# Expert tokens gathered one step ahead, into two buffers, in a two-layer transformer kernel

**Trace summary.** The page is one execution under the profiler, slowest core; times in us unless marked ns, Lnnn a source line. Parts: engine busy times, 40 slices in busy tenths (PEclk is TensorE's granted clock), DMA queues, the critical chain, the costliest instruction groups (busy, mean ns, idle before and its releaser), DMA issues. The chain is left out here.

```text
span 1423.9 us, 22391 instructions
## 1 busy us (share of the span) xinstructions
PE 1238.0 (87%) x7632; PEld 918.6 (65%) x7632; DVE 908.7 (64%) x1517; ACT 662.0 (46%) x1391; POOL 704.6 (49%) x701
## 2 busy tenths in 40 slices
PE   3968859999999999999999989989975879788785
PEld 3746747776677777777777767667753455555552
DVE  5488955564555566555788886677655755657454
ACT  2332324443544544544444445656524637474552
POOL 1335744544544454454566667666833615243234
PEclk9878789999999999999999999999987879889796
DMA  7000011211311121121013113323310000000001
GB/s 240 1 1 1 2 54 52 99 50 50 100 48 49 55 94 65 56 78 52 26 38 126 39 36 64 41 27 68 41 23 0 1 0 1 1 1 1 0 2 59
DMA packets 27790, 62.04 MB, mean 44 GB/s; under 512 B 5585, under 2 KB 12242, under 8 KB 27314
## 3 DMA queue, kind: packets, MB, share of 16 engines
q1 hardware_dynamic: 18690, 38.58, 8.1%
q0 software_dynamic: 7712, 20.98, 7.0%
q10 hardware_dynamic: 1296, 1.36, 0.3%
HBM read 52.51 MB, written 8.39 MB: 43 GB/s over the span
## 5 line engine op out<-in xcount | busy, mean ns | idle before, releaser
L517 POOL TENSOR_SCALAR pr<-pr,rl 128x128 f32<-128x128 f32 (+3 forms) x256 | 220.7, 874 | 2.4 <-DVE rl L980 1.6
L651 ACT ACTIVATE pr<-ps,nmax 128x128 f32<-128x128 f32 (+3 forms) x256 | 132.0, 524 | 151.8 <-DVE nmax L965 138.1
L510 POOL TENSOR_TENSOR qs<-qs,rope_q 128x512 f32<-128x512 f32 x64 | 82.8, 1294 | 232.4 <-ACT qs L664 232.4
L1460 PE MATMUL ps<-kr,qr 128*128 128x128 f32 (+3 forms) x512 | 181.3, 477 | 0.0
L1517 PE MATMUL ps<-pT,vt 128*128 128x512 f32 (+3 forms) x512 | 160.7, 457 | 12.4 <-DVE pT L1008 10.5
L1517 PEld LDWEIGHTS ps<-pT,vt 128*128 128x128 f32 x512 | 99.0, 200 | 72.6 <-issue 38.5
L1446 PE MATMUL ps<-wo,ctxT 128*128 128x256 f32 x512 | 129.9, 399 | 10.8 <-DVE acc L943 10.2
L965 DVE TENSOR_REDUCE nmax<-ps 128x1 f32<-128x128 f32 (+3 forms) x256 | 114.6, 485 | 38.7 <-PE ps L1461 33.2
L577 POOL TENSOR_SCALAR_AFFINE_SELECT sq<-sq 128x512 f32<-128x512 f32 (+1 forms) x48 | 51.4, 1071 | 176.1 <-ACT sq L719 176.1
L975 DVE TENSOR_TENSOR qr<-ps,rope_q 128x512 f32<-128x512 f32 x64 | 44.1, 689 | 134.1 <-PE ps L1308 59.9
L684 ACT COPY ctxT<-ps 128x512 f32<-128x512 f32 x64 | 37.5, 585 | 197.1 <-PE ps L1517 197.1
(11 more groups left out here) (225 smaller groups left out, 3013.6 us busy)
## 6 DMA issues: line engine op xcount, KB each, us to landing
wgu<-in_wgu SPq DMA_DIRECT2D x32, 384.0 KB, 3.3
wraw<-in_wqkv SPq DMA_DIRECT2D x9, 768.0 KB, 4.5
wdn<-in_wdn SPq DMA_DIRECT2D x32, 192.0 KB, 3.3
expert_rows<-eo POOLq DMA_DIRECT2D x32, 128.0 KB, 3.0
acc<-in_x SPq DMA_DIRECT2D x4, 512.0 KB, 5.9
xn_rows<-xn SPq DMA_DIRECT2D x4, 512.0 KB, 3.4
wo<-in_wo SPq DMA_DIRECT2D x8, 256.0 KB, 2.6
grow<-expert_rows,slot POOLq DMA_INDIRECT x96, 3.8
```

The costliest lines, as they stand in the source:

```text
L510: nc.gpsimd.tensor_tensor(t[:], t[:], table[:, 1, :], ALU.mult).then_inc(crossed, 1)
L517: nc.gpsimd.tensor_scalar(row, row, rl[:, qb:qb + 1], 1.0, ALU.mult, ALU.mult).then_inc(norm_rdy, 1)
L651: nc.scalar.activation(pr[(j - 1) % 2][:, c:c + n], ps[:, 3 * 512 + c:3 * 512 + c + n], ACT.Exp, bias=nmax[:, qb:qb + 1], accum_out=lsum[: ...
L1460: mm(ps[:, 3 * 512 + c:3 * 512 + c + n], qr[:, qb * P:(qb + 1) * P], kr[:, 0:n], start=True, stop=False)
```

**Timings so far.**

| | before |
|---|---|
| median of 3 runs | 1427.93 us |
| profiled execution, its own time | 1425.56 us |
| its span | 1423.9 us |
| TensorE busy (matmul) | 1238.0 us, 87% |
| VectorE busy | 908.7 us, 64% |
| GpSimd busy | 704.6 us, 49% |
| ScalarE busy | 662.0 us, 46% |
| mean granted TensorE clock | 0.92 of full speed |
| TensorE busy from 205 to 690 us | 468.38 of 485 us |

**Reference program.**

```python
x = x + attn0(xn, Wq, Wk, Wv, Wo) + moe(xn, ...)          # 16 heads of 128, causal, rope
def moe(x, ...):                                          # T = 2048 tokens, E = 64, K = 6, CAP = 64
    ...
    buf_tok = jnp.full((E, CAP), T, jnp.int32).at[sorted_e, pos].set(sorted_tok, mode='drop')
    ...
    xp = jnp.concatenate([xf, jnp.zeros((1, h), x.dtype)], axis=0)
    gx = xp[buf_tok]                                      # the gather: 64 tokens of each expert
    gu = jnp.einsum('ech,ehi->eci', gx, gate_up_proj)
    g, u = jnp.split(gu, 2, axis=-1)
    hid = jax.nn.silu(g) * u
    eo = jnp.einsum('eci,eih->ech', hid, down_proj) * buf_w[..., None]
    routed = jnp.zeros((T + 1, h), x.dtype).at[buf_tok.reshape(-1)].add(eo.reshape(-1, h))[:T]
    ...
```

**Patch.** The index tile gets one column more, set to 0, for a gather past the last pair. `ids_now`, `gx` and its semaphore exist twice. Pair 0 is gathered ahead of the loop, and step q gathers pair q + 1 into the other buffer, at the same place in GpSimd's order. The step's transposes on TensorE wait for the semaphore of their own buffer. One gather more is issued in all (33), and the first gather of the combining stage waits for it.

```diff
-        ids = sb("ids", [P, EPAIRS], U32)
+        ids = sb("ids", [P, EPAIRS + 1], U32)
...
-        ids_now = sb("ids_now", [P, 1], U32)
-        gx = sb("gx", [P, D])
+        ids_now = [sb(f"ids_now{n}", [P, 1], U32) for n in range(2)]
+        gx = [sb(f"gx{n}", [P, D]) for n in range(2)]
...
-            def gather_tokens(q):
+            def gather_tokens(q, u):
                 settle(pool)
-                chain.then(nc.gpsimd.tensor_copy(ids_now[:], ids[:, bass.ds(q, 1)]))
+                chain.then(nc.gpsimd.tensor_copy(ids_now[u][:], ids[:, bass.ds(q, 1)]))
                 settle(pool)
-                nc.gpsimd.indirect_dma_start(gx[:], None, xn_dram, bass.IndirectOffsetOnAxis(ap=ids_now[:], axis=0)).then_inc(gx_ld, 16)
+                nc.gpsimd.indirect_dma_start(gx[u][:], None, xn_dram, bass.IndirectOffsetOnAxis(ap=ids_now[u][:], axis=0)).then_inc(gx_ld[u], 16)
...
                 if g == GATHER_FROM:
                     pool.wait_ge(eo_st, EO_STORED)
+                    pool.wait_ge(gx_ld[0], 16 * (EPAIRS // 2 + 1))
...
                 if experts:
-                    gather_tokens(g - PER * EXPERTS_AT)
+                    gather_tokens(g - PER * EXPERTS_AT + 1, (j + 1) % 2)
...
             pool.wait_ge(att_ld, 48)
+            nc.gpsimd.memset(ids[:, EPAIRS:EPAIRS + 1], 0)
...
             pool.wait_ge(zero_st, 16)
+            gather_tokens(0, 0)
             chain.loop(EXPERTS_AT, SHARED_AT, PER, lambda i: iteration(i, experts=True))
...
-                v.tensor_tensor(ids[:], idf[:], occ[:], ALU.add).then_inc(ids_rdy, 1)
+                v.tensor_tensor(ids[:, 0:EPAIRS], idf[:], occ[:], ALU.add).then_inc(ids_rdy, 1)
...
-            def turn_tokens(q):
-                pe.wait_ge(gx_ld, 16 * (q + 1))
+            def turn_tokens(q, u, loads):
+                pe.wait_ge(gx_ld[u], 16 * loads)
                 pe.wait_ge(bank6_free, q + 1)
                 for kc in range(KC):
-                    last = mm(bank(6, kc * P, (kc + 1) * P), gx[:, kc * P:(kc + 1) * P], ident[:], is_transpose=True, start=True, stop=True)
+                    last = mm(bank(6, kc * P, (kc + 1) * P), gx[u][:, kc * P:(kc + 1) * P], ident[:], is_transpose=True, start=True, stop=True)
...
                     if experts:
-                        turn_tokens(q)
+                        turn_tokens(q, u, PER // 2 * (i - EXPERTS_AT) + j // 2 + 1)
```

More of the change, by code:

```diff
@@ L329, in build @@
         mask_rdy, pos_ps, pos_rdy, onehot_rdy, onehot_used, ids_rdy = (sem(n) for n in ("mask_rdy", "pos_ps", "pos_rdy", "onehot_rdy", "onehot_used", "ids_rdy"))
-        gx_ld, gxT_ps, gxT_rdy = sem("gx_ld"), sem("gxT_ps"), sem("gxT_rdy")
+        gx_ld = [sem(f"gx_ld{n}") for n in range(2)]
+        gxT_ps, gxT_rdy = sem("gxT_ps"), sem("gxT_rdy")
         wexp_ld = [sem(f"wexp_ld{n}") for n in range(2)]
```

**Estimate beforehand.** TensorE was taken to set the expert stage's pace: 31 times 0.3 us is 9.3 us, plus 4.7 us makes 14, 13 without three steps' share, 11 taken as kept. Forecast 1417 us, range 1409 to 1426.

**Effect.** The edit saved 1.2% of the run time.

The changed kernel took 1406.47 us (median of 4 runs, 1401.88 to 1409.66); the kernel before, with one more run beside it, 1425.54 us (4 runs). The ratio is 0.9883, 95% interval 0.9839 to 0.9927: 0.7 to 1.6% faster, at best estimate 1.2%, 17 to 19 us. The profiled execution took 1409.66 us with a span of 1408.0 us.

The account below looks back on a forecast made before the run.

Parts of the forecast that it names:

- The longest waits: Four windows of the expert stage: gather waits of 2.3, 2.1, 0.8 and 0.7 us, exceeding 0.3 by 4.7 us together.
- The wait of an ordinary step: Token transposes in steps 2 to 32: TensorE waits 0.3 us for the gather, 31 times, 9.3 us in all.
- The three turns of the loop: Three steps where VectorE's copy of turned tokens holds TensorE 2.0 to 2.3 us; they will not pass their 0.3 on.
- The first pair: Start of the expert stage: keeps its 13 us wait, since its gather starts at the same point; second gather delays GpSimd 2 us.
- The way to the other side: Expert steps: ScalarE's and VectorE's chains end just behind TensorE, wait only moves, 1427 to 1436 us; within 0.5% 0.30, slower 0.06.

**Why the prediction named the cause and sized it too small.**

**The cause was right.** The prediction said that TensorE sets the pace of the expert stage and waits in 31 steps for a gather that lands about 0.3 us after the last projection matmul. Measured: the waits for the gather, 8.5 us in the profile, are all gone, TensorE is busy for 14.49 of 14.49 us in a step, and no other wait took their place in these steps. With two token buffers but each gather in its own step, the steps stayed at 15.0 and 14.2 us. With the gather left alone and TensorE's transposes moved behind other work, the pair of steps fell to 28.31 us, as with the change (28.32), and the kernel took 1409.96 us.

**The size was wrong, and two terms of the sum failed.** Forecast: 1417 us, 11 us less, range 1409 to 1426. Measured: 1406.47 us, 19 us less than 1425.54; timed again, ratio 0.988, 17 us. The baseline explains about 2 us of the distance to the forecast, 1427.93 us in the first three runs and 1425.5 to 1426.0 us in the larger sets. The steps are counted from one pair's transposes to the next pair's: 31 in all, of which 27 are neither the first nor a turn of the loop. By the forecast 28 ordinary waits gave 8.4 us and the longest ones 2.7 us more; in the two profiles of the kernels before and after the 27 steps gave 10.7 and 6.9 us, and the first step another 0.9 us, 0.6 of it by the granted clock (0.83 before, 0.85 after).

- *The longest waits were worth 2.7 us more than ordinary ones by the forecast (4.7 us, less 2 us that might only move), and were worth 6.9 us.* None moved: the four (2.25, 2.07, 0.8 and 0.7 us) stood in the steps in which other loads fill the DMA engines, and a lead of a whole step hid them fully, as these steps too are 14.49 us long now. Start to start they made their steps 5.4 us longer than their like. The longest cost more than itself: in the next step the granted clock was 0.89 on average, part of it at 1.2 GHz, and that step took 15.71 instead of 14.25 us. This price of the clock, 1.5 us, had no term in the sum.
- *The wait of an ordinary step was taken as 0.3 us, and costs 0.4 us.* The 0.3 us is the gap between the starts of two matmuls. After a stall the token weights start to load together with their transpose and not 0.24 us ahead of it, and the matmuls behind lose another 0.15 us (in 15 of the 27 steps) or 0.06 us (in the other 12) until the usual pace is back, by their starts in the profiles. Ordinary steps fell from 14.9 and 14.2 us to 14.49 and 13.84 us. The sum closes to 0.3 us: over 27 steps the gaps shrank by 13.3 us, the losses behind them by 3.1 us and the clock gave 1.5 us, 17.9 us together, and the steps fell by 17.65 us.

**The three turns of the loop** were said to keep their wait for VectorE's copy and pass nothing on. The wait stayed (6.7 us in three). The three turns took 55.0 us before and 59.8 and 57.4 us in two profiles after, 52.0 to 59.8 us over all kernels run, by how long TensorE ran at 1.2 GHz behind its wait of 2 us. Multiplied by the granted clock they are 49.9 us before and 49.6 and 48.8 us after, so by this estimate 0.3 to 1.0 us was won there and not nothing. What decides the clock was not tried.

**The first pair** was said to keep its wait of 13 us, and it still waits: 10.8 us in the profile after and 13.3 us start to start in the second one (13.57 less 0.24). The second gather behind it did no visible harm.

**The way to the other side** (the wait only moves to ScalarE's or VectorE's chain; 1427 to 1436 us) did not come true: with a second copy of the index ahead of each gather, each step grew by the 0.4 us by which the gap grew, so there was no such chain just behind TensorE in that direction, and the full busy share after the change shows none in the other.

**The lead that is needed** differs by step. Copying only the index ahead, with a single token buffer, issued the gather 0.7 us sooner; it brought all but two of the ordinary steps to their final length and 0.8% (0.992, 0.9887 to 0.9953). What the full step of lead adds is the loaded steps, where a gather took up to 5.8 us to land against 2.8 us as a rule: the 27 steps took 395.4 us with the index alone and 383.3 us with the change, and 3.4 us of that difference is the lower clock behind two of the waits.

The main cause, then: TensorE no longer waits for the gather, which shortened 27 steps by 17.65 us. About 10.7 us of it is the 0.4 us stall of every step, and about 7 us is the extra stalls of the four steps with loaded DMA engines and the lower clock behind one of them (these steps were 0.6, 2.2, 0.7 and 2.0 us above their like, and the one at the lower clock 1.5 us).

**What to carry to other kernels.**

Read a late operand from the starts of the matmuls around it, compare the gap with the usual pace, and add what the matmuls behind it lose; the idle time that the profile lists (8.5 us here) was half of what was to be won (17.65 us). Look at which steps share the DMA engines with large loads: a transfer that is just in time otherwise is late there, and a lead of one whole step covers both. Where a buffer for the lead is dear, moving the consumer behind other work of the same engine gave the same ordinary steps without one.

**What the runs showed of the hardware that was not expected.**

- GpSimd starts an indirect DMA 0.80 us after the copy that feeds it, but a second copy only 0.17 us after the first. With the index copied a step earlier it starts the indirect DMA after 0.30 us of idle time, so 0.5 of the 0.80 us are there only when the copy stands just ahead of that DMA; what the time is spent on is not shown.
- A wait of TensorE of 2 us or more for the gather was followed by a step at a mean granted clock of 0.89 in six cases of ten over all profiles: behind 2.25 us in the kernel before, twice behind 2.4 us with the index ahead, twice behind 2.1 us with two buffers and each pair gathered in its own step, and behind 2.0 us with the later transposes. In the other four, among them 2.07 us in the kernel before and the longest of all (2.75 us), the clock stayed at 1.00. So the length of the wait alone does not decide it.
- Most of the spread between runs of one kernel is the granted clock. With two buffers and each pair gathered in its own step, ten spans from 1405.0 to 1432.6 us had granted clocks from 0.934 to 0.918, and their products lie between 1310.8 and 1317.5 us. Multiplied out in this way, ten runs showed that nothing was won, where the times alone left up to 0.8% open.
